# Order of the expert items around the router, and the state-space output by token halves, in a two-layer block

**Profile.** The page is one execution under the profiler, slowest core; times in us unless marked ns, Lnnn a source line. Parts: engine busy times, 40 slices in busy tenths (PEclk is TensorE's granted clock), DMA queues, the critical chain, the costliest instruction groups (busy, mean ns, idle before and its releaser), DMA issues.

```text
span 424.7 us, 6862 instructions
## 1 busy us (share of the span) xinstructions
PE 413.5 (97%) x2424; PEld 292.0 (69%) x2430; DVE 346.8 (82%) x698; ACT 249.1 (59%) x781; POOL 35.8 (8%) x58
## 2 busy tenths in 40 slices
PE   8999999999999999999999999999999999999897
PEld 3454455788885757678676686785496799837496
DVE  5989999987999799689899998978887697746821
ACT  3477898688647778748986578564505263220220
POOL 0010000030000001001001000110010014101000
DMA  8699110501002015993555835698337979730000
GB/s 265 236 187 407 45 59 2 199 2 48 4 2 99 1 51 123 223 297 76 123 124 102 200 68 100 156 199 348 74 79 270 389 250 244 145 125 2 2 2 25
DMA packets 14591, 56.80 MB, mean 134 GB/s; under 512 B 1824, under 2 KB 2912, under 8 KB 13280
## 3 DMA queue, kind: packets, MB, share of 16 engines
q1 hardware_dynamic: 11104, 39.31, 25.3%
q0 software_dynamic: 3456, 17.11, 21.4%
HBM read 41.40 MB, written 0.26 MB: 98 GB/s over the span
## 4 chain that ended last, share of the span: by engine, by line
PE 77%; DVE 10%; issue 6%; ACT 3%; DMA 3%; POOL 0%; ACTq 0%; DVEq 0%; POOLq 0%
PE PS L482 11%; PE PS L1820 10%; PE PS L453 9%; PE PS L455 9%; PE PS L454 9%; PE PS L1849 3%; PE PS L535 3%; PE PS L1287 3%; DMA lutw_dt.float<-luttmp_dt.float 2%; PE PS L1835 2%; PE PS L492 1%; PE PS L1153 1%; PE PS L1295 1%; PE PS L1135 1%; PE PS L374 1%
## 5 line engine op out<-in xcount | busy, mean ns | idle before, releaser
L605 ACT ACTIVATE sq_dt.float<-PS 128x128 bf16<-128x128 f32 x256 | 67.0, 278 | 26.9 <-PE PS L455 20.4
L482 PE MATMUL PS<-s_dt.float,ctx_ring_dt.float 128*128 128x512 f32 x128 | 57.8, 593 | 0.0
L605 ACT ACTIVATION_READ_ACCUMULATOR sq_dt.float<-PS 128x1 f32 x256 | 53.6, 209 | 0.0
L453 PE MATMUL PS<-wkc_dt.float32r,ctx_hi_dt.float32r 128*128 128x512 f32 x128 | 51.5, 402 | 0.2
L455 PE MATMUL PS<-wkc_dt.float32r,ctxT_ring_dt.float32r 128*128 128x512 f32 x128 | 50.0, 390 | 0.0
L454 PE MATMUL PS<-wkT_dt.float32r,ctx_hi_dt.float32r 128*128 128x512 f32 x128 | 49.9, 390 | 0.0
L687 ACT ACTIVATE luttmp_dt.float<-low_bit_dt.float,vec_dt.float,small_dt.float 128x1536 f32<-128x1536 uint8 x24 | 38.5, 1654 | 8.5 <-DMA lutw_dt.float<-luttmp_dt.float 8.5
L1820 PE MATMUL PS<-wch_dt.float,xs_dt.float 128*128 128x512 f32 x96 | 42.0, 592 | 0.0
L482 PEld LDWEIGHTS PS<-s_dt.float,ctx_ring_dt.float 128*128 128x128 f32 x128 | 23.6, 190 | 23.6 <-issue 23.0
L700 POOL DMA_DIRECT2D lutw_dt.float<-luttmp_dt.float x21 | 18.2, 868 | 234.5 <-DVE luttmp_dt.float L694 234.5
L694 DVE SCALAR_TENSOR_TENSOR luttmp_dt.float<-idx_dt.float,luttmp_dt.float 128x1536 f32<-128x1536 uint8 x21 | 36.5, 1752 | 0.0
(11 more groups left out here) (305 smaller groups left out, 849.5 us busy)
## 6 DMA issues: line engine op xcount, KB each, us to landing
lutw_dt.float<-luttmp_dt.float POOLq DMA_DIRECT2D x21, 768.0 KB, 6.1
wch_dt.float<-in_chunks SPq DMA_DIRECT2D x5, 1024.0 KB, 8.1
ctxT_ring_dt.float<-in_ctxT SPq DMA_DIRECT2D x8, 512.0 KB, 3.4
ctx_ring_dt.float<-in_ctx SPq DMA_DIRECT2D x8, 512.0 KB, 3.5
keysT_dt.float<-in_ctxT SPq DMA_DIRECT2D x8, 512.0 KB, 6.9
keys_dt.float<-in_ctx SPq DMA_DIRECT2D x8, 512.0 KB, 7.3
zu_dt.float<-in_wproj SPq DMA_DIRECT2D x1, 2048.0 KB, 7.3
A_first_dt.float<-in_wproj SPq DMA_DIRECT2D x1, 2048.0 KB, 8.1
```

The lines of the kernel that those rows point to most:

```text
L453: nc.tensor.matmul(o, x_hi, hi[:, c, :], start=c == 0, stop=False)
L482: last = nc.tensor.matmul(mix_bank(b, c), keysr[k][:, t, c * 128:c * 128 + 128], sS[k][:, t, :], start=t == 0, stop=t == KT - 1)
L605: last = nc.scalar.activation(sq[:, (4 * hf + g) * D:(4 * hf + g + 1) * D], key_bank(b, 2 * t + hf)[:, g * D:(g + 1) * D], ACT.Square, acc ...
```

**Timings so far.**

| | before |
|---|---|
| median of 3 runs | 426.92 us (426.8 to 428.3) |
| profiled execution | 426.5 us, span 424.7 us |
| TensorE busy | 413.5 us (97%) |
| VectorE busy | 346.8 us (82%) |
| ScalarE busy | 249.1 us (59%) |
| granted TensorE clock, mean | 1.0 |
| chain that ended last, by engine | PE 77%, DVE 10%, issue 6%, ACT 3%, DMA 3% |

**Task.**

```python
# state-space layer, its end
h_mod = Cmat * h
out = jnp.einsum('bls,ds->bld', h_mod, Woutproj) + D[None, None, :] * x_conv
...
# mixture of experts: 8 experts, the best 2 of each token weighted
router_logits = jnp.einsum('bsh,he->bse', hidden_states, Wr)
topk_logits, selected = jax.lax.top_k(router_logits, TOP_K)
router_probs = jax.nn.softmax(topk_logits, axis=-1)
out = jnp.zeros_like(hidden_states)
for e in range(NUM_EXPERTS):
    w_e = jnp.where(selected == e, router_probs, 0.0).sum(axis=-1, keepdims=True)
    g = jnp.einsum('bsh,hi->bsi', hidden_states, Wg[e])
    g = jnp.clip(jax.nn.silu(g), -SWIGLU_LIMIT, SWIGLU_LIMIT)
    u = jnp.einsum('bsh,hi->bsi', hidden_states, Wu[e])
    h = jnp.einsum('bsi,ih->bsh', g * u, Wd[e])
    out = out + h * w_e
...
x = x + _L0_attn_ref(_layernorm(x, axis=-1), ...)
x = x + _L0_ffn_ref(_layernorm(x, axis=-1), ...)
x = x + _L1_xattn_ref(_layernorm(x, axis=-1), ctx_2048, mask_BxS2_bk0)
```

**Patch.** The list of items becomes A of 6, then 0 to 5 whole, then A of 7, B of 6, B of 7. The gate and up matmuls of the first item are issued ahead of the router's. The weights of expert 6 are loaded twice. The state-space output goes to two PSUM banks, one for each half, each with its own signal; residual, statistics and inverse deviation are done by half. Two unread matmuls fewer are issued ahead of the turn and one fewer behind it. On VectorE `activate(0)` moves ahead of the router's work, and the subtraction of expert 3 moves from ahead of the loop into it, as those of 4 and 5 move on by one pass.

```diff
-        XC = {"proj": 1, "ssm": 2, "moe": 3, "read": 5, "rot": 7, "ffn": 9}
-
-        ITEMS = [(e, (0, 1)) for e in range(NE - 2)] + [(e, (j,)) for j in range(TT) for e in (NE - 2, NE - 1)]
+        XC = {"proj": 1, "ssm": 2, "moe": 4, "read": 6, "rot": 8, "ffn": 10}
+
+        ITEMS = [(NE - 2, (0,))] + [(e, (0, 1)) for e in range(NE - 2)] + [(NE - 1, (0,)), (NE - 2, (1,)), (NE - 1, (1,))]
+        LOADS = [e for e, _ in ITEMS[:NE + 1]]
+        LOADED = list(range(NE + 1)) + [NE - 1]
...
-            for e in range(4, NE):
-                sp.wait_ge(gu_full, 2 * (e - 4) + 2)
-                sp.dma_start(wgu[e - 4], io["gate_up"][e]).then_inc(ld_e[e - 4], 16)
-                sp.dma_start(keys_all[:, e, :, :], io["ctx"][e]).then_inc(ld_w["keys"], 16)
+            for n in range(4, len(LOADS)):
+                sp.wait_ge(gu_full, 2 * (n - 4) + 2)
+                sp.dma_start(wgu[n % 4], io["gate_up"][LOADS[n]]).then_inc(ld_e[n % 4], 16)
+                if n < B:
+                    sp.dma_start(keys_all[:, n, :, :], io["ctx"][n]).then_inc(ld_w["keys"], 16)
...
             pe.wait_ge(hm_ready, 1)
             for j in range(TT):
-                last = nc.tensor.matmul(o[:, j, :], sz[:, j * 128:j * 128 + 128], w_ssmo, start=False, stop=True,
-                                        skip_group_check=True)
-            last.then_inc(ssm_out_full, 1)
-
-            keep_clock(15, 6)
+                nc.tensor.matmul(bank(SSM_OUT[j])[:, 0:C], sz[:, j * 128:j * 128 + 128], w_ssmo, start=False, stop=True,
+                                 skip_group_check=True).then_inc(ssm_out_full, 1)
+
+            keep_clock(13, 6)
             turn_half(2, 0)
             turn_half(2, 1)
-            keep_clock(2, 2)
-            pe.wait_ge(hT_ready, 3)
...
+            keep_clock(1, 2)
...
+            pe.wait_ge(hT_ready, 2)
+            gate_up(0)
+            pe.wait_ge(hT_ready, 3)
+            route()
             pe.wait_ge(hT_split, 2)
-            gate_up(0)
             gate_up(1)
             pe.wait_ge(ld_down, 16)
             down(0)
...
-                if n + 2 < NE - 2:
-                    hi_of_experts(n + 2)
+                if 1 < n + 1 < NE - 2:
+                    hi_of_experts(n + 1)
...
-            nc.vector.tensor_tensor(x, x, bank(5, TT, C), ALU.add).then_inc(x_ready, 1)
-
-            norm()
+            for j in range(TT):
+                dve.wait_ge(ssm_out_full, j + 1)
+                nc.vector.tensor_tensor(x[:, j, :], x[:, j, :], bank(SSM_OUT[j])[:, 0:C], ALU.add).then_inc(x_ready, 1)
+                dve.wait_ge(x_ready, XC["ssm"] + j)
+                step(nc.vector.bn_stats(st[:, j, :], x[:, j, :]))
+                nc.vector.bn_aggr(mv[:, j, :], st[:, j, :]).then_inc(ln_var, 1)
+            for j in range(TT):
+                dve.wait_ge(ln_rstd, 9 + j)
+                nc.vector.tensor_scalar(h[:, j, :], x[:, j, :], mv[:, j, 0:1], rs[:, j:j + 1], ALU.subtract, ALU.mult)\
+                    .then_inc(ln_done, 1)
             read_turned(0)
             read_turned(1)
...
+            activate(0)
             route_logits()
             route_best(0)
-            activate(0)
+            activate(1)
             lo_of_experts(2)
-            activate(1)
             route_best(1)
-            lo_of_experts(3)
             route_weights()
             add_expert(0)
             for n in range(2, 7):
                 activate(n)
-                if n + 2 < NE - 2:
-                    lo_of_experts(n + 2)
+                if n + 1 < NE - 2:
+                    lo_of_experts(n + 1)
                 add_expert(n - 1)
```

More of the change, by code:

```diff
@@ L1004, in same_place @@
         def same_place(n):
-            return n - 2 if n < 8 else n - 4
+            return n - 2 if n < 9 else n - 4
         def gate_bank(n):
@@ L1014, in build @@
         HIDDEN, SUMMED = ((2, 3, 6, 7), (0, 4, 2, 3)), (5, 6)
-        FFN_PARTS = ((0, 4), (4, 6))
+        FFN_PARTS, SSM_OUT = ((0, 4), (4, 6)), (5, 1)
         def tail_sync(sp):
@@ L1022, in tail_sync @@
             sp.wait_ge(kx_full, 64)
-            for e in range(4):
-                sp.dma_start(wgu[e], io["gate_up"][e]).then_inc(ld_e[e], 16)
+            for n in range(4):
+                sp.dma_start(wgu[n], io["gate_up"][LOADS[n]]).then_inc(ld_e[n], 16)
             sp.wait_ge(st_full, 32)
@@ L1095, in tail_pe, with route @@
             last.then_inc(ssm_p, 1)
-            o = bank(5, TT, C)
             for j in range(TT):
                 for c in range(CT):
-                    nc.tensor.matmul(o[:, j, c * 128:c * 128 + 128], xc[:, c, j * 128:j * 128 + 128],
-                                     diagD[:, c, :], start=j == 0 and c == 0, stop=False, skip_group_check=True)
+                    nc.tensor.matmul(bank(SSM_OUT[j])[:, c * 128:c * 128 + 128], xc[:, c, j * 128:j * 128 + 128],
+                                     diagD[:, c, :], start=c == 0, stop=False, skip_group_check=True)
             pe.wait_ge(hm_ready, 1)
             for j in range(TT):
-                last = nc.tensor.matmul(o[:, j, :], sz[:, j * 128:j * 128 + 128], w_ssmo, start=False, stop=True,
-                                        skip_group_check=True)
-            last.then_inc(ssm_out_full, 1)
-            keep_clock(15, 6)
+                nc.tensor.matmul(bank(SSM_OUT[j])[:, 0:C], sz[:, j * 128:j * 128 + 128], w_ssmo, start=False, stop=True,
+                                 skip_group_check=True).then_inc(ssm_out_full, 1)
+            keep_clock(13, 6)
             turn_half(2, 0)
             turn_half(2, 1)
-            keep_clock(2, 2)
-            pe.wait_ge(hT_ready, 3)
[L1112 to L1117, removed]
+            keep_clock(1, 2)
+            def route():
+                o = bank(7, TT, NE)
+                for j in range(TT):
+                    for c in range(CT):
+                        last = nc.tensor.matmul(o[:, j, :], hT[:, c, j * 128:j * 128 + 128], wr[:, c, :],
+                                                start=c == 0, stop=c == CT - 1)
+                last.then_inc(route_full, 1)
             def gate_up(n):
                 e, halves = ITEMS[n]
-                k, t = n % 2, tokens(halves)
+                t, place = tokens(halves), LOADED[n] % 4
                 split = len(halves) == 2
@@ L1125, in gate_up @@
                 else:
-                    pe.wait_ge(ld_e[e % 4], 32)
+                    pe.wait_ge(ld_e[place], 16 * (LOADED[n] // 4 + 1))
                 if n > 1:
@@ L1134, in gate_up @@
                             if not split:
-                                last = nc.tensor.matmul(o[:, m, t], wgu[e % 4][:, i, w], hT[:, c, t], start=c == 0,
+                                last = nc.tensor.matmul(o[:, m, t], wgu[place][:, i, w], hT[:, c, t], start=c == 0,
                                                         stop=c == CT - 1)
                                 continue
[L1138 to L1141, removed]
+                            hi, lo = wgu_hi[e % 2][:, i, w], wgu_lo[place][:, i, w]
+                            nc.tensor.matmul(o[:, m, t], hi, hT_hi[:, c, t], start=c == 0, stop=False)
+                            nc.tensor.matmul(o[:, m, t], hi, hT_lo[:, c, t], start=False, stop=False)
+                            last = nc.tensor.matmul(o[:, m, t], lo, hT_hi[:, c, t], start=False, stop=c == CT - 1)
                     last.then_inc(gu_full, 1)
@@ L1346, in hi_of_experts @@
             def hi_of_experts(e):
-                act.wait_ge(ld_e[e % 4], 16 * (e // 4 + 1))
+                n = e + 1
+                act.wait_ge(ld_e[n % 4], 16 * (n // 4 + 1))
                 if e > 1:
-                    act.wait_ge(gu_full, 2 * e - 2)
-                nc.scalar.activation(wgu_hi[e % 2], wgu[e % 4], ACT.Copy).then_inc(gu_hi_ready, 1)
+                    act.wait_ge(gu_full, 2 * n - 2)
+                nc.scalar.activation(wgu_hi[e % 2], wgu[n % 4], ACT.Copy).then_inc(gu_hi_ready, 1)
             hi_of_experts(0)
@@ L1440, in tail_pool @@
                 deviations_of(6 + j, slice(j, j + 1))
-            deviations_of(8, slice(0, TT))
+            for j in range(TT):
+                deviations_of(8 + j, slice(j, j + 1))
             add_terms(pool, LUT_STEPS, range(2, 3))
@@ L1450, in tail_pool @@
                 for j in range(TT):
-                    deviations_of(2 * k + 3 + j, slice(j, j + 1))
+                    deviations_of(2 * k + 4 + j, slice(j, j + 1))
         def tail_dve(dve, step):
[L1454 to L1459, removed]
             def first_stats(j):
@@ L1516, in lo_of_experts @@
                 dve.wait_ge(gu_hi_ready, e + 1)
-                nc.vector.tensor_tensor(wgu_lo[e % 4], wgu[e % 4], wgu_hi[e % 2], ALU.subtract).then_inc(gu_split, 1)
+                k = (e + 1) % 4
+                nc.vector.tensor_tensor(wgu_lo[k], wgu[k], wgu_hi[e % 2], ALU.subtract).then_inc(gu_split, 1)
             lo_of_experts(0)
-            dve.wait_ge(ssm_out_full, 1)
```

(13 more changed lines are left out.)

**Forecast.** TensorE was taken to set the pace from 333.67 to 372.76 us, nearly without a gap. Starting the list 1.45 us sooner, less the router's 0.91 us, saves 0.54 us: 426.4 us predicted, range 425.4 to 427.4.

**After the run.** The edit hardly moved the run time (-0.45%).

| | before | after |
|---|---|---|
| median of 16 runs each | 427.16 us | 425.79 us |
| after / before | | 0.9955 (95%: 0.9943 to 0.9968) |
| profiled execution | 426.5 us, span 424.7 us | 425.8 us, span 424.2 us |
| TensorE busy | 413.5 us | 413.5 us |
| granted TensorE clock, mean | 1.0 | 1.0 |

The change made the kernel faster by 0.45%. Of 427.16 us that is 1.92 us, with an interval of 1.37 to 2.43 us. The forecast was 0.54 us. The ratio is worked out from all the fast runs, without the one run of the kernel before that took 471.81 us, and is not the quotient of the two medians, which differ by 1.37 us. The two spans differ by only 0.5 us, and that is no measure of the change: the state-space output matmuls, ahead of which the kernels do nearly the same work, start at 326.94 us in one trace and at 327.99 us in the other. So stretches are measured from there.

A forecast was written before the change was run, and what follows sets the result against it.

The forecast's parts named there:

- within 0.5%: Whole kernel: time changes by no more than 0.5% either way, chance 0.92; faster by more 0.05, slower by more 0.03.
- The step that failed: TensorE, 333.67 to 372.76 us: runs nearly without a gap, so only removing work or moving it ahead of 333.67 shortens it.
- The sum for the moved half item: Start of TensorE's expert list: 1.45 us sooner, less the router's 0.91 us now inside the list, gives 0.54 us less.
- The router's term: Router's eight matmuls, before expert 0: their 0.91 us now lies inside TensorE's expert list and is subtracted from the gain.
- The start: First matmul of TensorE's expert list: at about 332.2 us instead of 333.67, 1.45 us sooner.
- wait for hT of half A: Sixteen moved matmuls (1.95 us) ahead of the router: need only half A's hT, no split; its copy estimated at 332.1 us.
- The token halves: Before half A's copy to hT: make it only a little earlier, as VectorE still does both norms first; estimate 332.1 us.
- The way to the other side: Expert passes with a table term: VectorE falls behind, TensorE waits in two or three; about 428.3 us, no own chance given.
- VectorE just fits: Expert pass with subtraction (1.23 us) and table term (1.75 us): VectorE about 4.6 us against TensorE's 4.7 us.
- the reload of 512 KB: Loads of weights: one more reload of 512 KB, said to be far from its use.

**Why the prediction was right in direction and too small.**

**The main cause of the measured 0.45%.** The stretch from the state-space output to the end of the experts went from 45.82 to 44.05 us, in the traces by two parts of like size. Half an item's gate and up (1.79 us) left the list behind expert 0, while expert 0 starts only 0.90 us later: 0.89 us net. And a stall of TensorE ahead of the down matmuls of the sixth item went, the other 0.88 us: a gap of 0.76 us and 0.10 us more up to the gate and up behind it. The prediction had the first part alone. Its range held the measured 425.79 us, and so did its "within 0.5%" with 0.45%, by their width: the gain was forecast at 0.54 us and measured at 1.92 us.

**The step that failed** is the first: that TensorE runs its list of experts "nearly without a gap", so that only moved work can shorten it. The whole list was taken to be filled from its two ends; its middle, where the timeline shows TensorE waiting 0.60 us for an activation of VectorE (0.76 us between the matmuls), was not read. That activation came late by a chain: GpSimd's adding transfer of a table part, the table leaf on ScalarE that overwrites that part and waits for it, the sixth item's silu behind the leaf in ScalarE's order, and the activation. With the kernel before and only the leaf moved behind that silu, the stretch was 44.96 us and the ratio 0.9984 (0.9973 to 0.9996); with only the table term computed, and so the transfer issued, 3.07 us earlier it was again 44.96 us, at 0.9983 (0.9971 to 0.9996). With the leaf moved in the changed kernel nothing was gained (44.06 us against 44.05).

**Why the new order removes the stall.** ScalarE's order ties the leaf to the fifth item by number and VectorE's order ties the transfer to the third. With a half item in first place the third item comes sooner: the transfer was issued 2.05 us earlier behind the output and took 7.84 us instead of 9.66, so the activation was ready 3.88 us sooner (31.05 us behind the output instead of 34.93). TensorE needed it only 1.78 us sooner (32.44 instead of 34.22), because the sixth item's down matmuls now stand behind a whole item's gate and up and not behind a half one's. A lateness of 0.71 us, 0.76 with the step from VectorE to TensorE, became 1.39 us to spare. Of the 3.88 us the earlier issue is 2.05, which is only 0.27 us more than the 1.78, and the shorter transit 1.82. By these numbers the earlier issue alone would not have closed the gap, but no run held the transit and moved the issue alone.

**The sum for the moved half item** was right in kind and too small. It said 1.45 us sooner (333.67 less its 332.2 is 1.47) less the router's 0.91 us, so 0.54 us; measured were a start 1.69 us sooner and 0.81 us from the router's first matmul to expert 0's, so 0.88 us. The router's term was too large by 0.10 us: before, the second part of hT's split on VectorE ends at 333.62, 0.05 us ahead of expert 0 (with the token halves alone 0.06 us), and so ends the router's 0.91 us; behind the moved half item the split is there at 334.34 and expert 0 starts at 335.62. The start was too late by 0.24 us. The list was taken to wait for hT of half A. With the new order alone it does: the copies start 5.02 us and the list 5.50 us behind the output. With the token halves half A's copy ends 4.83 us behind the output (332.82) and the list starts at 5.04, because TensorE first turns half B, which waits for half B's norm, and then runs one unread matmul from 332.81 on.

**The token halves** were taken to bring "little", and alone they do: 45.52 us instead of 45.82 and a ratio of 1.0001 (0.9984 to 1.0018). Behind the new order they bring 0.57 us in the traces (44.62 us to 44.05). The runs give the two parts otherwise: the new order alone has a ratio of 0.9991 (0.9977 to 1.0004), both together 0.9955. Of two kernels timed side by side, the new order alone took 426.33 us and the changed kernel with the leaf moved, which has the changed kernel's stretch, 425.23 us (12 and 6 runs): 1.10 us apart. There is one trace for each kernel, and why the runs give the halves more and the order less than the traces do stays open.

**The way to the other side**, VectorE behind in the passes that also hold a table term, did not come about: behind its second and third terms TensorE's down matmuls still follow each other every 4.55 us, as before. That VectorE just fits was right. It was closer than forecast: activation, subtraction, addition and term take 0.68 + 1.22 + 0.87 + 1.75 = 4.52 us against 4.55 us a pass, where the prediction had 4.6 against 4.7. That the reload of 512 KB is far from its use was right too; nothing waited for it.

**The clock** played no part: it was granted at 1.0, the full 2.4 GHz, in both traces.

**What to carry to other kernels.**

A TensorE at 97% busy can still hide a stall as large as the change under study; read the whole list for idle time in brackets, not only its ends, before saying that it has none. Side work on an in-order engine that waits for a transfer holds up whatever stands behind it, so put such work behind the instruction that TensorE needs next. A stall that is tied to item numbers moves when items of another length are put in front: after a reordering, work out for each tie when it is ready and when it is needed.

**What the runs showed of the hardware.**

The adding transfer (768 KB, issued by GpSimd) took 9.66 us when it was issued 0.2 us behind a 512 KB load of SyncE and 0.6 us behind another (9.6 and 9.7 us in two more kernels), 7.84 us when these stood 1.0 and 1.3 us ahead of it (8.0 us in two more), and 6.9 us at 1.7 and 2.1 us in one kernel; the shortest in the kernel is 5.7 us. The Trainium skill, "DMA: Bandwidth & Descriptors", section "Issuing engines are not separate DMA queues", says that transfers started by different engines run on the same 16 DMA engines and interleave. That the transfer is shorter the further ahead the loads stand agrees with that, but no run changed the loads alone.

The start of the program shifts whole executions: in seven traces the output matmuls, with nearly the same instructions ahead of them, start between 326.94 and 327.99 us, a spread of 1.05 us, which is over half of what the change is worth. In the changed kernel the first weights (in_wk_nat) came later by the trace: TensorE's first matmuls of it start at 8.57 us instead of 7.72 us.

From the start of VectorE's last instruction to the end of the span it takes 2.7 to 2.8 us in the three kernels with the new order (2.76 in the changed one) and 2.5 to 2.6 us in the four without (2.55 in the one before). What a run's device time has beyond its span goes the other way: 1.53 us in the mean over the runs of the changed kernel, and 1.80 us over 29 runs of the kernel before. The two nearly cancel, 0.21 us more inside the span and 0.27 us less outside it. So the trace's 1.77 us can stand beside the measured 1.92 us (1.37 to 2.43) as they are. The cause of both is open.
